# First layer of a graph network: GpSimd makes the lowest bf16 part of two of three chunks, and issues its 48 pair gathers between them

## What was changed

For chunks 0, 1, 3, 4, 6, 7, ... (42 of 62) GpSimd computes `low`, after `rest` is done; VectorE goes straight on to the next chunk. VectorE still makes it for the other 20 and for the four chunks of straddling pairs. The gathers of pairs, before issued all at the start, are issued one after each of the first 48 chunks. The semaphore for `low` becomes one per buffer. The slow way is as before.

```diff
+        def lowest(eng, b, tiles):
+
+            mid = rest[b][:].rearrange("p t d -> p (t d)").bitcast(BF16).rearrange("p (t d e) -> p t d e", d=D, e=2)
+            return eng.tensor_tensor(low[b][:, 0:tiles, :], rest[b][:, 0:tiles, :], mid[:, 0:tiles, :, 1], ALU.subtract)
+
+        def by_gpsimd(n):
+
+            return n < CHUNKS and n % 3 < 2
...
-                for h in range(SECOND):
+                def straddling(h):
                     nc.gpsimd.indirect_dma_start(
                         second[:, h, :], None, by_pair,
                         bass.IndirectOffsetOnAxis(ap=k.idx2[:, h + 1:h + 2], axis=0)).then_inc(s_second, 16)
...
                     if not slow:
-                        pool.sem_inc(k.s_passed, 1)
+                        for n in range(CHUNKS):
+                            if by_gpsimd(n):
+                                pool.wait_ge(s_rest, n + 1)
+                                lowest(nc.gpsimd, n % 2, T).then_inc(s_split[n % 2], 1)
+                            if n < SECOND:
+                                straddling(n)
                         return
+                    for h in range(SECOND):
+                        straddling(h)
...
-                    pe.wait_ge(s_split, n + 1)
+                    pe.wait_ge(s_split[b], n // 2 + 1)
...
-                    dve.wait_ge(s_rest, n + 1)
-                    mid = rest[b][:].rearrange("p t d -> p (t d)").bitcast(BF16).rearrange("p (t d e) -> p t d e", d=D, e=2)
+                    if slow or not by_gpsimd(n):
+                        dve.wait_ge(s_rest, n + 1)
                     c.wait()
-                    v.tensor_tensor(low[b][:, 0:tiles, :], rest[b][:, 0:tiles, :], mid[:, 0:tiles, :, 1], ALU.subtract).then_inc(s_split, 1)
+                    if slow or not by_gpsimd(n):
+                        lowest(v, b, tiles).then_inc(s_split[b], 1)
```

More of the change, by code:

```diff
@@ L933, in relation_layer @@
         zeros = tile("zeros_r", [1, 512], BF16)
-        s_zero, s_second, s_idx, s_got, s_in, s_high, s_rest, s_split, s_used, s_all, s_dve, s_passed, s_ends = (
-            sem(n + "_r") for n in ("s_zero", "s_second", "s_idx", "s_got", "s_in", "s_high", "s_rest", "s_split", "s_used",
+        s_zero, s_second, s_idx, s_got, s_in, s_high, s_rest, s_used, s_all, s_dve, s_passed, s_ends = (
+            sem(n + "_r") for n in ("s_zero", "s_second", "s_idx", "s_got", "s_in", "s_high", "s_rest", "s_used",
                                     "s_all", "s_dve", "s_passed", "s_ends"))
-        s_rec = [sem(f"s_rec_r{b}") for b in range(2)]
+        s_rec, s_split = ([sem(f"{n}{b}") for b in range(2)] for n in ("s_rec_r", "s_split_r"))
         records_v = k.records.rearrange("(n s p e) c -> n p s e c", s=TS, p=P, e=SUPER)
```

## What the kernel has to compute

```python
head = entity_emb[edge_index[0]]
tail = entity_emb[edge_index[1]]
rel = relation_emb[edge_type]
att_scores = jax.nn.sigmoid(jnp.concatenate([head, rel], axis=-1) @ att_w + att_b)
neighbor_emb = att_scores * tail
aggr_emb = jax.ops.segment_sum(neighbor_emb, edge_index[0], num_segments=6250)
return jnp.tanh(aggr_emb @ W_w.T + W_b)
```

## Baseline

| | |
|---|---|
| median of 3 runs | 4974.1 us (4972.87 to 4975.65) |
| profiled execution | 4976.63 us, its span 4974.9 us |
| busy in the span | PE 54%, DVE 77%, ACT 56%, POOL 66% |
| 2400 to 2450 us, inside the stage | PE 45.10, DVE 47.78, ACT 12.64, POOL 0.00 of 50 us |
| the 48 gathers of pairs (L974) | 76.7 us of GpSimd, 1597 ns each, all before 2400 us |

### Its profile

How to read it: one execution, slowest core, us unless ns; L and a number is a source line. 1 busy time by engine, 2 the same in 40 slices (tenths; PEclk the granted TensorE clock), 3 DMA queues, 4 the chain that set the end, 5 groups by cost and what they waited for, 6 DMA issues and landing times. The chain is left out here.

```text
span 4974.9 us, 70793 instructions
## 1 busy us (share of the span) xinstructions
PE 2698.0 (54%) x21110; PEld 1687.2 (34%) x21110; DVE 3849.9 (77%) x9123; ACT 2768.6 (56%) x5413; POOL 3258.6 (66%) x3388
## 2 busy tenths in 40 slices
PE   7777766667666766663988333333333333333333
PEld 7644444444444444443888111111111111111113
DVE  8999888889888888884998277666677666676664
ACT  4166666666665666651223466666666666666653
POOL 0057777777777777777200677777777777777774
PEclk9555555555555555555676655555555555555555
DMA  5222222222222222225875544444444444444431
GB/s 60 63 80 88 88 87 88 77 88 87 88 82 83 88 87 88 77 72 115 168 154 83 112 117 120 127 127 127 119 123 121 127 127 122 121 120 127 127 91 36
DMA packets 691471, 507.86 MB, mean 102 GB/s; under 512 B 588445, under 2 KB 605213, under 8 KB 691108
## 3 DMA queue, kind: packets, MB, share of 16 engines
q1 hardware_dynamic: 573012, 246.99, 21.4%
q0 software_dynamic: 108736, 196.93, 13.9%
q10 hardware_dynamic: 9360, 59.56, 3.1%
HBM read 289.96 MB, written 213.26 MB: 101 GB/s over the span
## 5 line engine op out<-in xcount | busy, mean ns | idle before, releaser
L623 POOL DMA_INDIRECT records<-rec,place x1612 | 1550.9, 962 | 747.8 <-issue 465.6
L1393 POOL DMA_INDIRECT got_a<-kv_table,idx_a x1612 | 1527.0, 947 | 502.5 <-issue 484.6
L858 DVE SCALAR_TENSOR_TENSOR same_before<-p_src,src_f,before 128x128 bf16<-128x128 f32 x1612 | 775.0, 536 | 0.0
L1557 DVE TENSOR_TENSOR prod<-got_a,wide 128x1664 f32<-128x1664 f32 x62 | 117.0, 1888 | 570.3 <-DMA got_a<-kv_table,idx_a 570.3
L666 PE MATMUL p_src<-fields,select 3*128 3x512 bf16 x434 | 248.4, 572 | 562.3 <-DVE same_before L858 561.9
L1414 PE MATMUL p_z<-attr_t,w_t 128*128 128x512 f32 x248 | 219.0, 987 | 588.6 <-ACT soft L1458 588.6
L1418 PE MATMUL p_a<-relu,w_t 128*128 128x512 f32 x248 | 229.0, 1027 | 524.8 <-DVE relu L1541 337.7
L641 PE MATMUL p_look<-table_low,lo_hot_t 128*128 128x98 bf16 x1612 | 410.2, 281 | 0.0
L641 PE MATMUL p_look<-table_rest,lo_hot_t 128*128 128x98 bf16 x1612 | 409.7, 280 | 0.0
L641 PE MATMUL p_look<-table,lo_hot_t 128*128 128x98 bf16 x1612 | 402.3, 278 | 0.0
L722 ACT ACTIVATE gate_s<-logit 128x4 f32<-128x4 f32 x434 | 88.0, 203 | 549.0 <-DVE logit L818 549.0
(11 more groups left out here) (376 smaller groups left out, 8358.3 us busy)
## 6 DMA issues: line engine op xcount, KB each, us to landing
sums<-packed_a ACTq DMA_DIRECT2D x62, 936.0 KB, 3.9
q_starts<-zero_q SPq DMA_DIRECT2D x62, 884.0 KB
rec_r<-records SPq DMA_DIRECT2D x124, 442.0 KB, 5.3
qin<-q_starts SPq DMA_DIRECT2D x62, 884.0 KB, 7.1
attr_a<-records SPq DMA_DIRECT2D x62, 442.0 KB, 5.1
records<-rec,place POOLq DMA_INDIRECT x1612
got_a<-kv_table,idx_a POOLq DMA_INDIRECT x1612
stage<-in_edge_attr SPq DMA_DIRECT2D x61, 416.0 KB, 3.9
```

The lines of the kernel that those rows point to most:

```text
L623: nc.gpsimd.indirect_dma_start(k.records, bass.IndirectOffsetOnAxis(ap=place[b][:, t:t + 1], axis=0), rec[b][:, t, :], None).then_inc(s_se ...
L858: last = v.scalar_tensor_tensor(same_before[:, first:first + j + 1, :].rearrange("p g e -> p (g e)"), p_src[:, 0:(j + 1) * P], k.src_f[:, ...
L1393: nc.gpsimd.indirect_dma_start(got[b][:, t, :], None, k.kv_table, bass.IndirectOffsetOnAxis(ap=idx[b][:, t:t + 1], axis=0)).then_inc(s_got ...
```

## On the chip

Slower: a run takes 1.2% more time than it did.

The kernel took 5035.1 us in the median (5034.5 to 5035.5, 4 runs) against 4973.9 us before: 1.0123 of the time, 95% interval 1.0111 to 1.0135, 61 us slower. The profiled execution has a span of 5033.1 us, 58.2 more than before.

A forecast was written before the change was run, and what follows sets the result against it. The prediction took VectorE to bound the aggregation at 6.01 us a chunk. With VectorE losing 3.6 us where it saved 1.89, 42 x 1.7 = +72 us gave 5046 us, range 4990 to 5072; slower was given 0.88.

The forecast's parts named there:

- What bounds the stage: First layer's aggregation: VectorE sets the pace at 6.01 us a chunk; TensorE's pass takes about 5.4, then waits for low.
- issuing the gathers one by one removes nothing that is waited for: GpSimd, aggregation stage: spreading the 48 gathers of pairs was to save no waiting time.
- The case held likeliest: Aggregation: GpSimd's SBUF read shuts out VectorE's two-input operations while it lasts; +72 us, kernel 5046 us.
- The sum of that case: Aggregation, 42 chunks: VectorE loses 3.6 us where it saved 1.89; 42 x 1.7 = +72 us.
- VectorE loses the whole of each subtraction: Aggregation: each GpSimd subtraction, taken as 3.6 us, costs VectorE its full length in 42 chunks.
- The later `low` by itself, with both engines running freely: Aggregation, two buffers: rounds of 13.2 and 11.5 us average 6.3 us a chunk; +19 us, kernel 4993 us.
- The strongest way to the other side: Aggregation: GpSimd's subtraction takes only 2.4 us beside a free VectorE; 5.93 us a chunk, kernel 4968 us.

## Afterwards

### Why the time went the way forecast, and by other terms than forecast

The change made the kernel slower by 61 us (5035.1 against 4973.9 us), because a GpSimd subtraction is longer than VectorE's, keeps VectorE waiting while it runs, and, by being in the program at all, lengthens GpSimd's scatters of the sort stage. In the profiled executions, 58.2 us apart, the three parts are:

| part | us | shown by |
|---|---|---|
| making `low` after `rest` takes 2.96 us instead of 1.89, and a chunk's buffer, one of two, comes free later | 20.7 | two GpSimd clears of the same 2.96 us, which read nothing: stage 427.6 us, against 406.9 before |
| VectorE's `rel` is held until GpSimd's subtraction ends | 19.1 | the same run against the change: stage 427.6 and 446.7 us |
| the 1612 scatters of the sort stage take 974 ns in the mean instead of 962 | 18.3 | one subtraction of 8 elements added to the kernel before: 18 us slower, the aggregation stage 407.2 us |

- What bounds the stage, as the prediction had it: VectorE, 6.01 us a chunk, with TensorE at 5.4 us close behind it and waiting for `low` (45.3 us in all). Right. It is why 79 us of work taken from VectorE gave nothing: its time went into waiting for TensorE (81 us of idle time end there, 3 before) and into `rel` (49.6 us busy, which 62 times 0.20 would make 12).
- That issuing the gathers one by one removes nothing that is waited for: right. That alone gave 4976.7 against 4976.0 us.
- The case held likeliest, that GpSimd's read of SBUF shuts VectorE out while it lasts: right as a mechanism, and seen directly. `rel` took 0.80 us in the mean with the subtraction and 0.20 with clears of the same length; with the subtraction run beside, for nobody's use, `rel` took up to 2.95 us and the stage 106.7 us more. The Trainium skill's page "SBUF — State Buffer", section "Who interferes with whom", says that a VectorE instruction with two SBUF inputs contends with a GpSimd instruction that reads SBUF and not with one that only writes; these runs agree, 801 and 198 ns.
- The sum of that case, 42 times (3.6 less 1.89) or 72 us, mis-sized the subtraction: it takes 2.96 us, not 3.6. The 3.6 was taken from a select at 1.4 ns an element and next to no fixed part; one subtraction of 8 elements took 1.36 us, so by estimate (2.96 less 1.36 over 1656 elements, as if their differently laid out inputs cost alike) an element costs about 1 ns on top of a fixed part of some 1.35 us. By the measured length the same sum gives 42 times 1.07, 45 us, against 39.8 in the stage.
- That VectorE loses the whole of each subtraction was wrong. `rel` was held for 0.9 us of each 2.96 (49.6 less 12 us, over 42), because VectorE spent the first part of it waiting for TensorE anyway: with no hold it waited 100 us for TensorE instead of 81. So the hold makes 19.1 us, less than half of what the stage lost, and 20.7 would be lost without it.
- The later `low` by itself, with both engines running freely, was priced too low. The prediction takes the mean of the chunks' ways through the two buffers; with 2.96 us put in it is (2 x 12.6 + 11.5) / 6 = 6.1 us a chunk, 0.1 more than before, some 6 us in all; measured were 20.7, and 43.9 with a `low` of 3.87 us. The mean lets a short way on one buffer make good a long one on the other, but VectorE and TensorE serve both buffers in order. Worked out chunk by chunk in that order, with times from these traces (4.03 us to the end of `rest`, from there 3.04 to the end of GpSimd's `low` or 1.93 to that of VectorE's, 0.33 to TensorE's first matmul, 5.4 for its pass, 0.14 to the next `rel`), a chunk takes 6.31 us against 5.94 with every `low` on VectorE, some 22 us over 62 chunks. That is an estimate; no run changes the order.
- The strongest way to the other side, a GpSimd subtraction of 2.4 us that runs beside VectorE freely and a kernel of 4968 us, was ruled out: it takes 2.96 us, it does not run freely, and 20.7 us are lost even without a hold. (By its own figures, 62 times 0.08 us gained, that case makes 4969; and the four VectorE operations of a chunk make 5.85 us, not 5.86. Neither moves the forecast.)
- The sort stage's 18 us were in no term. The forecast of 5046 us lies only 11 us off by luck: the aggregation stage, put at 72 us where it lost 39.8, stood in for them.

### What to carry to other kernels

Before an operation goes to GpSimd to relieve VectorE, look at the operands of what VectorE does meanwhile: with two inputs in SBUF on VectorE and a read on GpSimd the two took turns here. Run beside VectorE for nobody's use, 42 subtractions of 2.96 us lengthened the stage by 106.7 us, 2.5 each, where moving one frees 1.89. Work taken from the engine that sets the pace helps only as far as the next consumer can bear a later result; here TensorE had 0.6 us a chunk to spare and `low` came 1.07 us later. And compare the stages that the change doesn't touch: a third of this loss lay in one of them.

### What the runs showed that was not expected

One GpSimd tensor-tensor subtraction behind the sort, even of 8 elements, makes the sort's scatters 9 ns longer in the median: 967 ns in the three kernels that have one (the change, the one with the subtraction beside, the one with 8 elements), and 958 in the four that have none, two of which clear tiles on GpSimd instead. The 49 scatters of `q_starts` went from 958 to 969 ns with the change, while the 1612 gathers of `got_a` stayed at 944. Why is open; no run here shows it.

GpSimd's cost follows elements and not bytes in these clears: 1664 elements took 1.48 us in bf16 and 1.49 in f32, 1729 f32 1.54.

The 48 gathers of pairs on GpSimd took 2476 ns each when each began while VectorE's `low` ran, 1597 in the kernel before, and 1139 in the changed kernel, where two of three began behind GpSimd's own subtraction. That VectorE's reads hold them as well would fit, but is not shown.
